# Long convolution and adapter kernel: x, W and the first strip loaded at other times

### What does this kernel compute?

```python
def _L0_cond_ref(u, log_dt, C, log_A_real, A_imag, D, length):
    K = _get_kernel(log_dt, C, log_A_real, A_imag, Lq)     # K[h, l] = 2 Re sum_n Ct[h, n] exp(dtA[h, n] l)
    kf = jnp.fft.rfft(K, n=n)
    uf = jnp.fft.rfft(u, n=n)
    y = jnp.fft.irfft(uf * kf[None], n=n)[..., :Lq]
    y = y + u * D[:, None]
    mask = (jnp.arange(Lq)[None, :] < length[:, None]).astype(u.dtype)
    return y * mask[:, None, :]

def _L1_cond_ref(x, adapter_ids, base_weight, base_bias, lora_A_w, lora_B_w):
    result = jnp.einsum('bsd,od->bso', x, base_weight) + base_bias
    h = jnp.einsum('bsd,brd->bsr', x, lora_A_w[adapter_ids])
    result = result + jnp.einsum('bsr,bor->bso', h, lora_B_w[adapter_ids])
    return result.astype(x.dtype)

x = x + _L0_cond_ref(x, L0_cond_log_dt, L0_cond_C, L0_cond_log_A_real, L0_cond_A_imag, L0_cond_D, itok_B_78_3631)
x = x + _L1_cond_ref(x, itok_B_6_15, L1_cond_base_weight, L1_cond_base_bias, L1_cond_lora_A_w, L1_cond_lora_B_w)
```

### What was edited?

Seven pairs of x are loaded before the first store of K, in place of five, and the later pairs and the first half of A are issued at other heads. The two loads of W move from heads 22 and 24 to a place behind strip 31 and the first tile of x; its split moves likewise, on POOL behind the first two gathers of A, on ScalarE around the first tile's copies, and TensorE waits for it chunk by chunk in the first tile. The first strip is loaded in two pieces. TensorE runs 12 and 2 warming matmuls in place of 14 and 4. Two products of POOL for the coefficients come before the steps that wait for tanh.

```diff
--- before.py
+++ after.py
@@ -69,15 +69,14 @@
 AHEAD = 6
 EARLY = NH - 2
 NW = 4
-PRE = 5
-X_AT = {3: 5, 5: 6, 7: 7, 9: 8, 11: 9, 13: 10, 15: 11, 17: 12, 19: 13, 21: 14, 23: 15}
+PRE = 7
+X_AT = {5: 7, 7: 8, 10: 9, 13: 10, 15: 11, 17: 12, 19: 13, 21: 14, 23: 15}
 IDS_AT = 6
-A_AT, B_AT, W_AT = {8: 0, 12: 1}, {16: 0, 18: 1}, {22: 0, 24: 1}
+A_AT, B_AT = {9: 0, 12: 1}, {16: 0, 18: 1}
 SPLIT_A = {14: 0, 15: 1, 18: 2, 19: 3}
 SPLIT_B = {21: 0, 22: 1, 23: 2, 24: 3}
-SPLIT_W = {26: 0, 27: 1, 28: 2, 29: 3}
 K_AFTER = {2: 7, 3: 14}
-WARM_0, WARM_1 = 14, 4
+WARM_0, WARM_1 = 12, 2
 STEPS_AT = {2: (4, 5, 6, 7, 8, 9), 3: (11, 12, 13, 14, 15, 16)}
 QA = 2
 BC = AD * R // NW
@@ -184,7 +183,7 @@
         b_landed = [sem(f"b_landed{s}") for s in range(BS)]
         stored = [sem(f"stored{s}") for s in range(OS)]
         tab_hi_stored, tab_lo_stored = sem("tab_hi_stored"), sem("tab_lo_stored")
-        k_stored, pad_stored = sem("k_stored"), sem("pad_stored")
+        k_stored, pad_stored, strip_begun = sem("k_stored"), sem("pad_stored"), sem("strip_begun")
 
         pool_step, dve_step = sem("pool_step"), sem("dve_step")
         pos_ready, zeroed, eye_ready, own_ready = (sem(n) for n in ("pos_ready", "zeroed", "eye_ready", "own_ready"))
@@ -248,11 +247,11 @@
             for n in range(2, PRE):
                 load_pair(n)
 
-            def load_strip(h, s):
-
-                src = bass.AP(tensor=k_pad.tensor, offset=k_pad.offset + 2 * (h * PAD + 1),
-                              ap=[[2, P], [1, 2 * L]])
-                sp.dma_start(strip[:, s, :, :].rearrange("p l e -> p (l e)").bitcast(F32), src).then_inc(strip_landed[s], 16)
+            def load_strip(h, s, j0, j1, done):
+
+                src = bass.AP(tensor=k_pad.tensor, offset=k_pad.offset + 2 * (h * PAD + 1 + j0),
+                              ap=[[2, P], [1, 2 * (j1 - j0)]])
+                sp.dma_start(strip[:, s, j0:j1, :].rearrange("p l e -> p (l e)").bitcast(F32), src).then_inc(done, 16)
 
             sp.wait_ge(pad_stored, 16)
             for h in range(NH):
@@ -261,7 +260,11 @@
                         sp.wait_ge(k_stored, 16 * (k + 1))
                 if h >= SS:
                     sp.wait_ge(conv_done, h + 1 - SS)
-                load_strip(h, h % SS)
+                if h == 0:
+                    load_strip(h, 0, 0, L // 2, strip_begun)
+                    load_strip(h, 0, L // 2, L, strip_landed[0])
+                else:
+                    load_strip(h, h % SS, 0, L, strip_landed[h % SS])
                 if h in X_AT:
                     load_pair(X_AT[h])
                 if h == IDS_AT:
@@ -271,8 +274,6 @@
                     load_half(a_raw, a_t, A_AT[h], a_in)
                 if h in B_AT:
                     load_half(b_raw, b_rows, B_AT[h], b_in)
-                if h in W_AT:
-                    load_half(w_sb, w_t, W_AT[h], w_in)
 
             def load_x_tile(t, s):
                 sp.dma_start(x_t[:, s, :], x_tile[t]).then_inc(xt_landed[s], 16)
@@ -292,6 +293,8 @@
 
             sp.wait_ge(tab_lo, NW)
             load_x_tile(0, 0)
+            for n in range(2):
+                load_half(w_sb, w_t, n, w_in)
             load_x_tile(1, 1)
             store_table(0, b_hl[:, :, :].bitcast(F32), tab_hi_stored)
             store_table(1, b_lo, tab_lo_stored)
@@ -346,18 +349,18 @@
             link(g.tensor_tensor(sm[:, 4:6, :], par[:, 2:4, :], twice(ea[:, :]), ALU.mult))
             link(g.tensor_tensor(mm[:, 0, 0, :], sm[:, 4, :], sm[:, 6, :], ALU.subtract))
             link(g.tensor_tensor(mm[:, 0, 1, :], sm[:, 5, :], sm[:, 7, :], ALU.add))
+            link(g.tensor_tensor(mm[:, 1, 1, :], sm[:, 6, :], sm[:, 4, :], ALU.subtract))
+            link(g.tensor_tensor(mm[:, 1, 0, :], sm[:, 5, :], sm[:, 7, :], ALU.add))
             pool.wait_ge(th_ready, 1)
             g.tensor_scalar(rc[:, 1, :], th[:, :], -1.0, 1.0, ALU.mult, ALU.add).then_inc(rc_ready, 1)
             pool.wait_ge(rc_ready, 1)
-            link(g.tensor_scalar(th_1[:, :], th[:, :], 1.0, None, ALU.add))
+            link(g.tensor_scalar(th_1[:, :], th[:, :], 1.0, 1.0, ALU.mult, ALU.add))
             pool.wait_ge(turn_ready, 1)
             link(g.tensor_scalar(an[:, 0, :], turn, -0.25, None, ALU.is_lt))
             link(g.tensor_scalar(an[:, 0, :], an[:, 0, :], -0.25, None, ALU.add))
             g.tensor_tensor(cs_x[:, 0, :], an[:, 0, :], turn, ALU.add).then_inc(angle_ready, 1)
             pool.wait_ge(rec_ready, 1)
             g.tensor_tensor(ez[:, :], th_1[:, :], rr[:, 1, :], ALU.mult).then_inc(ez_ready, 1)
-            link(g.tensor_tensor(mm[:, 1, 1, :], sm[:, 6, :], sm[:, 4, :], ALU.subtract))
-            link(g.tensor_tensor(mm[:, 1, 0, :], sm[:, 5, :], sm[:, 7, :], ALU.add))
             four = mm[:, :, :, :].rearrange("p o t h -> p (o t) h")
             g.tensor_tensor(four, four, rr[:, 0, :].unsqueeze(1).to_broadcast((P, 4, NH)), ALU.mult).then_inc(scaled, 1)
             pool.wait_ge(scaled, 1)
@@ -390,14 +393,6 @@
                 pool.wait_ge(tab_hi, n + 1)
                 g.tensor_tensor(b_lo[:, n, :], b_raw[:, n, :], b_hl[:, n, :].bitcast(F32),
                                 ALU.subtract).then_inc(tab_lo, 1)
-            for c in range(LC):
-                pool.wait_ge(w_in[c // 2], 16)
-                d = w_sb[:, c, c * P:(c + 1) * P]
-                g.tensor_tensor(d, d, eye[:, :], ALU.add).then_inc(w_eye, 1)
-            pool.wait_ge(w_eye, LC)
-            for n in range(LC):
-                split_w(n)
-
             def gather(t, s):
 
                 for q in range(QA, BT):
@@ -415,6 +410,13 @@
             pool.wait_ge(ids_ready, 1)
             for t in range(TS):
                 gather(t, t)
+            for c in range(LC):
+                pool.wait_ge(w_in[c // 2], 16)
+                d = w_sb[:, c, c * P:(c + 1) * P]
+                g.tensor_tensor(d, d, eye[:, :], ALU.add).then_inc(w_eye, 1)
+                if c % 2:
+                    split_w(c - 1)
+                    split_w(c)
             pool.wait_ge(idx_ready, 1)
             pool.wait_ge(tab_hi_stored, 16)
             pool.wait_ge(tab_lo_stored, 16)
@@ -505,10 +507,10 @@
                     part = slice(n * AD // NW, (n + 1) * AD // NW)
                     act.wait_ge(a_in[n // 2], 16)
                     act.activation(a_hl[:, part, 0, :], a_raw[:, part, :], ACT.Copy).then_inc(a_hi_done, 1)
-                if h in SPLIT_W:
-                    n = SPLIT_W[h]
-                    act.wait_ge(w_eye, n + 1)
-                    act.activation(w_hi[:, n, :], w_sb[:, n, :], ACT.Copy).then_inc(w_hi_done, 1)
+            def split_w(n):
+
+                act.wait_ge(w_eye, n + 1)
+                act.activation(w_hi[:, n, :], w_sb[:, n, :], ACT.Copy).then_inc(w_hi_done, 1)
 
             def gather(t, s):
 
@@ -550,10 +552,14 @@
 
             act.wait_ge(ids_ready, 1)
             act.wait_ge(a_split, NW)
+            gather(0, 0)
+            split_w(0)
+            split_w(1)
             act.wait_ge(x1_early, 1)
             act.activation(by_head(xp[:, 0, :, 0, :], 0, EARLY), by_head(in_chunks(x_t[:, 0, :]), 0, EARLY),
                            ACT.Copy).then_inc(xhi_early, 1)
-            gather(0, 0)
+            split_w(2)
+            split_w(3)
             act.wait_ge(x1_done, 1)
             act.activation(by_head(xp[:, 0, :, 0, :], EARLY, NH), by_head(in_chunks(x_t[:, 0, :]), EARLY, NH),
                            ACT.Copy).then_inc(xhi_done, 1)
@@ -874,13 +880,18 @@
 
             def head(h):
 
-                pe.wait_ge(strip_landed[h % SS], 16 * (h // SS + 1))
+                if h == 0:
+                    pe.wait_ge(strip_begun, 16)
+                else:
+                    pe.wait_ge(strip_landed[h % SS], 16 * (h // SS + 1))
                 pe.wait_ge(xc_lo_done, h + 1)
                 if h >= ZS:
                     pe.wait_ge(z_masked, h + 1 - ZS)
                 terms = [(m, t, e) for m in range(LC) for t, e in ((0, 0), (0, 1), (1, 0))]
                 for n, (m, t, e) in enumerate(terms):
 
+                    if h == 0 and (m, t, e) == (LC // 2, 0, 0):
+                        pe.wait_ge(strip_landed[0], 16)
                     last = nc.tensor.matmul(z_ps[:, h % ZS, m * P:L], strip[:, h % SS, m * P:(m + 1) * P, t],
                                             xp[:, h % XS, 0:LC - m, e, :], start=(n == 0), stop=(n == len(terms) - 1))
                 last.then_inc(conv_done, 1)
@@ -918,6 +929,8 @@
                     pe.wait_ge(o_done, t + (1 - YS))
                 terms = [(c, e, w) for c in range(LC) for e, w in ((0, w_hi), (0, w_lo), (1, w_hi))]
                 for n, (c, e, w) in enumerate(terms):
+                    if first and s == 0 and n % 3 == 0:
+                        pe.wait_ge(w_split, c + 1)
                     last = nc.tensor.matmul(y_bank(s), xp[:, s % XS, c, e, :], w[:, c, :],
                                             start=(n == 0), stop=False)
                 last.then_inc(base_done, 1)
```

(1 more changed line is left out.)

### What does the profiler show before the change?

The page is one execution under the profiler, slowest core; times in us unless marked ns, Lnnn a source line. Parts: engine busy times, 40 slices in busy tenths (PEclk is TensorE's granted clock), DMA queues, the critical chain, the costliest instruction groups (busy, mean ns, idle before and its releaser), DMA issues.

```text
span 215.8 us, 4336 instructions
## 1 busy us (share of the span) xinstructions
PE 193.4 (90%) x1050; PEld 166.1 (77%) x1050; DVE 171.4 (79%) x364; ACT 115.5 (54%) x330; POOL 91.7 (42%) x144
## 2 busy tenths in 40 slices
PE   0049999998989899989999999999999999999992
PEld 0046999897978789968888888888888888888881
DVE  3987898779799668588997888878787878878652
ACT  2737353543644442257667565666666575656530
POOL 4740000004355487077556444545545364545500
PEclk9999999999999999999999999999999999999999
DMA  5925999999999999957667676766667677765233
GB/s 134 298 99 156 385 403 407 408 413 407 406 412 408 405 412 386 401 177 206 207 218 252 198 219 193 237 194 222 205 203 235 194 222 200 232 187 182 101 106 133
DMA packets 21376, 56.45 MB, mean 262 GB/s; under 512 B 3378, under 2 KB 3826, under 8 KB 21106
## 3 DMA queue, kind: packets, MB, share of 16 engines
q1 hardware_dynamic: 18226, 47.78, 61.5%
q0 software_dynamic: 2560, 8.39, 13.7%
q10 hardware_dynamic: 576, 0.13, 0.3%
HBM read 45.64 MB, written 10.65 MB: 261 GB/s over the span
## 4 chain that ended last, share of the span: by engine, by line
PE 72%; DMA 17%; DVE 5%; issue 1%; ACT 1%; POOL 1%; DVEq 0%
PE k_ps L921 21%; PE y_ps L921 21%; DMA strip<-k_pad 16%; PE z_ps L884 16%; PE z_ps L909 7%; PE y_ps L930 2%; PE y_ps L931 2%; PE k_ps L930 2%; PE k_ps L931 2%; DMA par<-params 1%; ACT mag L442 1%; PE y_ps L861 1%; DVE work L656 0%; DVE ex L598 0%; DVEq L89 0%
## 5 line engine op out<-in xcount | busy, mean ns | idle before, releaser
L884 PE MATMUL z_ps<-xp,strip 128*128 128x512 f32 (+3 forms) x384 | 65.0, 327 | 3.4 <-DMA strip<-k_pad 3.4
L884 PEld LDWEIGHTS z_ps<-xp,strip 128*128 128x128 f32 x384 | 59.8, 196 | 8.5 <-DMA strip<-k_pad 4.7
L411 POOL DMA_INDIRECT b_hl<-b_tab,b_idx x32 | 37.9, 1184 | 15.6 <-issue 9.9
L406 POOL CAST ag<-a_hl 128x128 fp32r x64 | 24.2, 381 | 43.3 <-PE z_ps L909 30.5
L921 PE MATMUL k_ps<-w_hi,xp 128*128 128x512 f32 x128 | 42.6, 393 | 0.0
L921 PE MATMUL y_ps<-w_hi,xp 128*128 128x512 f32 x128 | 42.5, 393 | 0.0
L519 ACT ACTIVATE ag<-a_hl 128x64 fp32r x128 | 25.7, 249 | 21.1 <-issue 21.0
L437 ACT ACTIVATE xp<-z_all 128x512 fp32r<-128x512 f32 x32 | 20.0, 628 | 28.2 <-PE z_ps L884 26.6
L713 DVE TENSOR_TENSOR xp<-z_all,xp 128x512 fp32r<-128x512 f32 x32 | 27.1, 849 | 4.7 <-ACT xp L437 4.5
L719 DVE TENSOR_TENSOR z_all<-z_ps,mask 128x512 f32<-128x512 f32 (+2 forms) x33 | 22.2, 672 | 7.5 <-PE z_ps L884 7.3
L921 PEld LDWEIGHTS k_ps<-w_hi,xp 128*128 128x128 f32 x128 | 24.0, 188 | 4.9
(11 more groups left out here) (116 smaller groups left out, 217.7 us busy)
## 6 DMA issues: line engine op xcount, KB each, us to landing
strip<-k_pad SPq DMA_DIRECT2D x32, 512.0 KB, 10.4
z_all<-x_conv SPq DMA_DIRECT2D x16, 512.0 KB, 11.1
x_t<-x_tile SPq DMA_DIRECT2D x32, 256.0 KB, 2.7
out<-a_raw SPq DMA_DIRECT2D x32, 256.0 KB, 2.4
a_raw<-a_t SPq DMA_DIRECT2D x2, 512.0 KB, 11.1
x_t<-b_rows SPq DMA_DIRECT2D x2, 512.0 KB, 12.3
w_sb<-w_t SPq DMA_DIRECT2D x2, 512.0 KB, 12.5
b_tab<-b_hl SPq DMA_DIRECT2D x1, 1024.0 KB, 8.7
```

The costliest lines, as they stand in the source:

```text
L406: last = g.tensor_copy(ag[:, s, :, :, q, :].rearrange("p c e r -> p e c r"), src)
L411: g.indirect_dma_start(out=b_hl[:, t % BS, :].bitcast(F32), out_offset=None, in_=b_tab, in_offset=bass.IndirectOffsetOnAxis(ap=b_idx[:, t: ...
L884: last = nc.tensor.matmul(z_ps[:, h % ZS, m * P:L], strip[:, h % SS, m * P:(m + 1) * P, t], xp[:, h % XS, 0:LC - m, e, :], start=(n == 0), ...
```

### What were the times without the change?

| | before |
|---|---|
| time, median of 3 | 217.97 us |
| profiled execution's own time | 217.77 us |
| span of its trace | 215.8 us |
| granted TensorE clock, mean | 1.000 |
| busy PE / DVE / ACT / POOL | 193.4 / 171.4 / 115.5 / 91.7 us |
| first and last start of a convolution matmul | 21.9 and 91.3 us |
| strip loads, median from issue to landing | 10.4 us |
| W loads, median from issue to landing | 12.5 us |

### What was expected?

The prediction took DMA, at a 409 GB/s ceiling, to bound the kernel until strip 25 lands at 77.6 us. With 2.6 + 0.5 us off the bias queue it summed 217.97 - 3.2 = 214.8, forecasting 214.6 us, range 212.8 to 216.4.

### Faster or slower?

About level: a run takes 0.38% less time than it did.

The changed kernel takes 216.88 us, the median of 20 executions (215.67 to 218.40), against 217.83 us for the kernel before (20 executions). The ratio is 0.9962, with a 95% interval of [0.9945, 0.9979]: faster, by 0.38%. The executions of the changed kernel spread over 2.7 us, and those of the kernel before over 0.9 us. Their mean granted clocks go with the time: the two at 0.996 took 215.67 and 216.12 us, the twelve from 0.988 to 0.991 took 216.24 to 217.09 us, the six from 0.980 to 0.984 took 217.56 to 218.40 us. The profiled execution is the slowest of all (218.40 us, span 216.4 us, clock 0.980), 1.5 us above the median; its trace shows more of the clock's loss than most executions had.

The account below looks back on a forecast made before the run.

Parts of the forecast that it names:

- the convolution ends earlier: Convolution: four loads fewer ahead of strip 25 save 5.1 us of DMA; by this path alone it ends some 5.3 us earlier.
- The coefficient chain: Before the convolution: POOL's two products, 0.77 us and a shorter one, leave the chain of coefficients; about 0.5 us stays saved.
- the queue up to the bias becomes 3.1 us shorter: DMA queue ahead of the bias: shorter only by two loads of x and the earlier start, 2.6 + 0.5 = 3.1 us.
- W's path just meets the first tile: Turn to the tiles: W lands near 82 us, then about 8 us of POOL, just meeting the first tile's products chunk by chunk.
- POOL's split costs nothing but its own 8 us: POOL after W's landing: splitting W was counted as about 8 us of POOL in W's path, with no other cost.
- The wait that the prediction did foresee: Start of the second tile: VectorE adds x only after the bias lands, so TensorE waits about 2 us.
- The outcome named as the strongest for the other side: W, its split and ScalarE's copies arrive some 5 us later, holding up tile and gathers: 218.8 us; slower was given 0.04.

### Why was the prediction wrong?

The change was forecast at 214.6 us (212.8 to 216.4), faster. It is faster, but with 216.88 us by 1 us only, where the forecast's sum took off 3.2 us (its terms, 2.6 and 0.5, give 3.1). The main cause is W's move: the loads of the weight matrix W and its split into a high and a low part were put behind the last strip, at the end of the convolution. With everything else of the change and W's loads and splits left beside the convolution the kernel took 215.05 us, 2.7 us less than before; with W's move alone it took 219.41 us, 1.7 us more than before (217.71 us). The loss arises where the convolution hands over to the tiles of the second stage, called the turn here.

- **That the convolution ends earlier: right in kind.** The prediction took four loads fewer ahead of strip 25, and 5.3 us. In the kernels that had W's loads out of heads 22 and 24 and x's loads as in the change, and whose clock stayed up in the convolution, the last head ended at 87.1 to 87.5 us, 4.1 to 4.4 us earlier than before (91.58). Two things took the rest: TensorE, rid of its stops for strips, ran into one of 1.2 to 1.5 us for VectorE's factors of K's group 3, and where the clock fell behind that stop, as in the profiled execution of the changed kernel, the last head ended at 89.17 us.
- **The coefficient chain: right in kind, a little small.** About 0.5 us was forecast; the step behind POOL's products began 0.32 us earlier, and the convolution 0.79 us earlier, with fewer warming matmuls and a first strip in two pieces.
- **That the queue up to the bias becomes 3.1 us shorter: this step failed.** It counted bytes and took the DMA engines to move 409 GB/s all the way (a mean, not their ceiling: the kernel before moved 423 GB/s from 86 to 88 us). But once TensorE sets the pace, a strip is asked for only every 1.95 us, 0.52 MB / 1.95 us = 269 GB/s, and W was issued only behind strip 31, at 78.3 us. From 74 to 82 us the engines moved 330, 272, 248 and 236 GB/s in place of 409: (4 x 409 - 1086) x 2 us = 1.1 MB less, 2.7 us at 409 GB/s. About 1.0 us of this was idle time of the engines, an estimate from their busy shares (0.87, 0.83, 0.88 and 1.04, where 409 GB/s went with 1.03). The rest is transfers that took longer: from 80 to 84 us, with W, the tables and the bias already issued, the engines were busy (1.04, 0.98) and moved 236 and 254 GB/s. Why, no run shows; with W loaded behind strips 26 and 28 they moved 404 and 438 GB/s there. The bias landed at 93.3 us, where it had landed at 93.1, and at 92.1 and 92.2 us in two variants (matmuls nobody reads in TensorE's waits; two of ScalarE's copies moved) whose clock stayed up in the convolution: 1 us earlier at best, not 3.1. With W back at heads 22 and 24 the queue stayed full to 80 us, and the bias landed at 90.5, 2.6 us earlier, most of what the count had promised.
- **That W's path just meets the first tile: this step failed too.** W landed at 85.0 us where 82 was forecast (83.3 and 83.5 in those two variants), and its split is four subtractions of POOL of 1.27 to 1.78 us each. The prediction looked at TensorE's need for the chunks alone. But ScalarE's copies of chunks 2 and 3 stood in its program ahead of its copy of the last two heads, and they read sums of POOL that stand behind its split of chunks 0 and 1. So the first tile could not begin before POOL had split two chunks, though its first product, with the gathered A, needs no part of W: a wait of 3.08 us where there had been 1.07. Moving those two copies took that wait to 1.2 us and brought out the one for the bias, 2.2 us, at the second tile, and the median stayed at 217.15 us (five of twelve executions, those with the clock up, took 215.34 to 216.03 us). Moving the bias ahead of W as well took this one away and left 216.06 us.
- **That POOL's split costs nothing but its own 8 us: wrong.** Now at the turn, it held up VectorE's short steps there, a cost that had no term. With W loaded behind strips 26 and 28 the bias was in time, and the kernel still took 216.05 us: in its trace two steps of 0.19 us took 0.80 and 0.93 us beside POOL's subtractions, 1.35 us more in sum, and the first tile waited 2.42 us, 1.35 us more than the 1.07 us before.
- **The clock: the sum had no term for it, and it fell.** It was at half behind the waits of 1.5 and 3.1 us. With matmuls that nobody reads in both waits the mean clock was 0.996 to 1.000 and the time 216.22 us, 0.7 us less than the changed kernel's. This loss is real, but smaller than W's move costs in all (1.8 us), and the spread of 2.7 us goes with it (0.8 us with those matmuls). The Trainium skill, "TensorE: Matmul & The Clock Gate", section "Part 1: The HAM clock gate", says that the array's clock is gated to half by default and that sustained activity releases it. The trace agrees: 0.50 from 93 to 94 us, behind the idle 3.08 us, and 1.00 again from 96 us on, with TensorE at work.

The wait that the prediction did foresee, 2 us at the second tile for the bias, never showed in the changed kernel's trace, since the first tile was later still; it was there underneath, and 2.2 us long once ScalarE's copies were moved. The outcome named as the strongest for the other side, W and its split 5 us too late and 218.8 us, had the right mechanism: W alone did bring 219.41 us on the kernel before.

What stays open: why the busy DMA engines moved so little from 80 to 84 us; why single executions of one kernel fall into groups of different clock; and how the part of the time without W's move that lies beyond the DMA splits between the loads of x, the first strip's pieces, the warming matmuls and POOL's order; no run took them apart. A later group 3 of K, which would take its wait away, wasn't tried.

### What carries over to other kernels?

A load moved to the end of a queue isn't free because the stage it leaves is bound by DMA: ask what its consumers gate, engine by engine in program order, and whether the queue is still full when it is issued there. When loads are issued by the consumer's progress, removing traffic in front can lower the rate (here from 409 to 272 GB/s) in place of bringing a later load forward; put the moved load where that slack is (behind strips 26 and 28 here), and keep its preparation away from the turn between two stages. When a stage's usual stop goes, look for the next one right behind it (here factors, then a copy's place, then the bias), and for what an idle TensorE's clock adds to it. And look at single executions before a trace is taken for all of them: here the profiled one was the slowest of twenty.

### What did the runs show of the hardware?

- Half clock came behind waits of TensorE of 2.2 to 3.1 us at the turn or at the second tile in all five such traces, not behind those of 1.07 us (before, and with W put back) and 1.16 us. Behind the wait for K's group 3 it came in the changed kernel (1.50 us) and in none of the kernels with the same wait at 1.20 to 1.41 us.
- VectorE's add of 128 x 32 elements took 0.19 us, and 0.80 and 1.05 us when POOL was subtracting 128 x 512 elements at the time; in both cases it ended within 0.05 us of a subtraction of POOL's. In three other traces the add began some 0.2 us before the end of POOL's subtraction and took 0.27 to 0.28 us, ending within 0.06 us of it. The Trainium skill, "SBUF — State Buffer", section "Who interferes with whom", says that VectorE and GpSimd share one pair of ports under an exclusive lock. These five traces agree with it.
